# A four-layer transformer block: where and by whom the context is split and normed, and ScalarE for two copies of the self-attentions

**Profiler page.** How to read it: one execution, slowest core, us unless ns; L and a number is a source line. 1 busy time by engine, 2 the same in 40 slices (tenths; PEclk the granted TensorE clock), 3 DMA queues, 4 the chain that set the end, 5 groups by cost and what they waited for, 6 DMA issues and landing times. The chain is left out here.

```text
span 2623.7 us, 36651 instructions
## 1 busy us (share of the span) xinstructions
PE 2089.5 (80%) x12644; PEld 1415.5 (54%) x12644; DVE 1469.3 (56%) x3375; ACT 1215.0 (46%) x2558; POOL 1230.6 (47%) x639
## 2 busy tenths in 40 slices
PE   1778999998777747615999999945699999999957
PEld 1555666664446425503777777633565555555436
DVE  2675777672445359474666666513456565656332
ACT  2553777774225127312666666612245454545412
POOL 1526555530004000000799999950047777777820
PEclk7886999998788669856999999976789999999978
DMA  6000000000113035015000000001400100000010
GB/s 207 1 26 13 1 14 1 1 1 7 30 64 111 8 77 131 15 41 189 1 1 20 20 1 1 1 14 33 110 0 1 26 1 13 13 1 0 1 65 9
DMA packets 54336, 83.55 MB, mean 32 GB/s; under 512 B 30348, under 2 KB 38428, under 8 KB 52464
## 3 DMA queue, kind: packets, MB, share of 16 engines
q1 hardware_dynamic: 54160, 81.30, 10.7%
HBM read 48.05 MB, written 20.64 MB: 26 GB/s over the span
## 5 line engine op out<-in xcount | busy, mean ns | idle before, releaser
L1183 POOL TENSOR_TENSOR l3cross_acc<-l3cross_PT,l3cross_acc 128x1024 f32<-128x1024 f32 (+1 forms) x176 | 417.8, 2374 | 78.4 <-ACT l3cross_PT L1348 55.1
L1183 POOL TENSOR_TENSOR l2cross_acc<-l2cross_PT,l2cross_acc 128x1024 f32<-128x1024 f32 (+1 forms) x176 | 419.5, 2384 | 25.5 <-POOL l2cross_acc L1183 0.4
L1399 DVE TENSOR_REDUCE l3cross_mx<-bank 128x1 f32<-128x400 f32 (+1 forms) x512 | 263.4, 562 | 139.9 <-PE bank L1278 134.0
L1348 ACT ACTIVATE l3cross_PT<-bank 128x512 f32<-128x512 f32 (+1 forms) x416 | 244.9, 599 | 195.2 <-PE bank L1268 184.5
L1006 DVE TENSOR_REDUCE l0cross_mx<-bank 128x1 f32<-128x400 f32 (+1 forms) x512 | 258.8, 565 | 127.4 <-PE bank L931 126.8
L1399 DVE TENSOR_REDUCE l2cross_mx<-bank 128x1 f32<-128x400 f32 (+1 forms) x512 | 267.1, 566 | 95.0 <-PE bank L1278 88.1
L1348 ACT ACTIVATE l2cross_PT<-bank 128x512 f32<-128x512 f32 (+1 forms) x416 | 245.9, 599 | 116.8 <-PE bank L1268 107.8
L974 ACT ACTIVATE l0cross_PT<-bank 128x512 f32<-128x512 f32 (+1 forms) x416 | 228.6, 605 | 109.6 <-PE bank L922 109.2
L1250 PE MATMUL bank<-l3cross_PT,l3cross_raw 128*64 128x512 f32 (+1 forms) x832 | 200.1, 634 | 0.7 <-ACT l3cross_PT L1348 0.7
L931 PE MATMUL bank<-l0cross_K,l0cross_Q 128*128 128x400 f32 (+1 forms) x512 | 184.0, 393 | 9.5 <-POOL l0cross_K L850 8.9
L1278 PE MATMUL bank<-l3cross_hi_lo,l3cross_Qh 128*128 128x400 f32 (+1 forms) x512 | 180.3, 390 | 12.4 <-DVE l3cross_mx L1399 10.9
(11 more groups left out here) (541 smaller groups left out, 4093.1 us busy)
## 6 DMA issues: line engine op xcount, KB each, us to landing
ctx_tok<-split_tok SPq DMA_DIRECT2D x4, 1248.0 KB
l1cross_tok<-ctx_tok SPq DMA_DIRECT2D x4, 1248.0 KB
ctx_tok<-l2split_tok SPq DMA_DIRECT2D x4, 1248.0 KB
l2self_Q<-l2self_HIQ SPq DMA_DIRECT2D x32, 128.0 KB, 2.5
l2self_K<-l2self_HIK SPq DMA_DIRECT2D x32, 128.0 KB, 2.5
ctx_hi_lo<-split_hi_lo SPq DMA_DIRECT2D x4, 801.0 KB
l0cross_hi_lo<-ctx_hi_lo SPq DMA_DIRECT2D x4, 801.0 KB, 4.3
l1cross_hi_lo<-ctx_hi_lo SPq DMA_DIRECT2D x4, 801.0 KB
```

What stands on the lines that cost most here:

```text
L1183: nc.gpsimd.tensor_tensor(o[0:r, :, :], x, y, ALU.add).then_inc(added, 1)
L1348: nc.scalar.activation(PT[0:r, tile % NP, 2 * hp:2 * hp + 2, :].rearrange("p h q -> p (h q)"), p_st[n % 3][0:r, :], ACT.Exp, scale=scale). ...
L1399: nc.vector.tensor_reduce(mx[u % 2][:, j, a, c:c + 1], p_s[s_at % 3][:, 0:CW[c]], AX.X, ALU.max).then_inc(max_done, 1)
```

**Timings so far.**

- time, median of 3 runs: 2618.2 us (2615.36 to 2618.87)
- the profiled execution: time / its span: 2625.43 us / 2623.7 us
- busy share of the span: PE / PEld / DVE / ACT / POOL: 80% / 54% / 56% / 46% / 47%
- granted TensorE clock, mean: 0.879 of full speed
- self-attention of layer 0: its first instruction: at 65.08 us
- cross-attention of layer 0: stretch with all engines at work: 200 to 636 us
- experts of layer 0: first and last load of weights issued: 677.18 and 746.70 us
- layer 2: heads of the self-attention: 955 to 1060 us
- layer 2: norm and split of the context: 1143.5 to 1214 us

**Computes.**

```python
x = x + _L0_xattn_ref(_layernorm(x), ctx_512, ...)   # 16 heads of 8: causal self-attention + attention to the context
x = x + _L0_ffn_ref(_layernorm(x), ...)              # top-2 of 8 experts, silu
x = x + _L1_xattn_ref(_layernorm(x), ctx_512, ctx_512, ...)
...
# layer 2, second attention: the context has a layernorm of its own
xn = _ln(x, lnx_g, lnx_b)
yn = _ln(y, lny_g, lny_b)          # y = ctx_512, over its 64 channels
...
x = x + _L3_xattn_ref(_layernorm(x), ctx_512, ...)
```

**Modification.** It moves the context's work and one engine's copies. At the start, the host passes the context turned (`ctxT`) and by rows (`ctx_rows`), x is the first load, and one stage, `first_norm`, norms and turns x and splits the context into buffers for all four batches: ScalarE rounds the high parts, VectorE and GpSimd subtract the low ones. The stores to DRAM are awaited by the SyncE program of `self_heads`. For layer 2, VectorE takes the moments of the context's rows inside `cross_units` (four row tiles in each of 13 units, `Moments`), which end as lines in DRAM. During the router and the experts of layer 0 these lines are loaded, spread over all partitions, and GpSimd norms and splits the turned context (`ContextNorm`) and SyncE stores it. `load_context`, `split_context` and the load, norm and split in layer 2 are gone. In `cross_units` VectorE makes the first unit's K in GpSimd's place, and items Z, M and V come 1, 1 and 3 ticks later. In `self_heads` ScalarE copies the weighted sums `zs` in both layers, and V in layer 2, in VectorE's place.

In the diff, removed lines of `load_context` and `split_context` are left out, as are sizes, names of semaphores and counts.

```diff
--- before.py
+++ after.py
...
+def first_norm(nc, name, g, x, xn, xnT, ctxT, tok_in, hi_lo, tok, one, ctx, stored):
+
+
+    with Space(nc, name) as s2:
+        stats, mv = s2("stats", [P, NT, 6]), s2("mv", [P, NT, 2])
+        std, rstd = s2("std", [P, NT]), s2("rstd", [P, NT])
+        with stage(nc, name, "moments", "std_done", "step", "turned", "kept", "made", "set_", "hi_done", "lo_done", "tok_hi", "tok_lo") as (
+                block, moments, std_done, step, turned, kept, made, set_, hi_done, lo_done, tok_hi, tok_lo):
             @block.sync
             def _(sp):
...
+                sp.wait_ge(set_, 1)
+                sp.dma_start(ctx.hi_one[:, CC, :], one[:]).then_inc(stored, 16)
                 for b in range(B):
...
+                    sp.wait_ge(hi_done, b + 1)
+                    sp.dma_start(ctx.hi_one[b, 0:CC, :], hi_lo[b][0:CC, :].bitcast(F32)).then_inc(stored, 16)
+                    sp.wait_ge(lo_done, b + 1)
+                    sp.dma_start(ctx.hi_lo[b, :, :], hi_lo[b][:].bitcast(F32)).then_inc(stored, 16)
+                for b in range(B):
                     sp.wait_ge(tok_lo, 2 * b + 2)
...
+                    sp.dma_start(ctx.tok[b, :, :, :], tok[b][:].bitcast(F32)).then_inc(stored, 16)
+
+            @block.gpsimd
+            def _(pool):
+                nc.gpsimd.memset(g.ident[:], 0.0).then_inc(made, 1)
+                pool.wait_ge(made, 1)
+                nc.gpsimd.affine_select(out=g.ident[:], in_=g.ident[:], compare_op=ALU.not_equal, fill=1.0, base=0,
+                                        pattern=[[-1, P]], channel_multiplier=1).then_inc(made, 1)
+                nc.gpsimd.memset(one[:], 1.0).then_inc(set_, 1)
+                for b in range(B):
+                    nc.gpsimd.memset(tok[b][:, :, CC:KA].bitcast(F32), 1.0).then_inc(set_, 1)
+                    nc.gpsimd.memset(tok[b][:, :, 2 * CC:KV].bitcast(F32), 0.0).then_inc(set_, 1)
+                pool.wait_ge(set_, 1 + 2 * B)
+                for b in range(B):
+                    pool.wait_ge(tok_hi, b + 1)
+                    for dst, src in ((slice(KA, 2 * CC), slice(0, CC - 1)), (slice(KV - 1, KV), slice(CC - 1, CC))):
+                        nc.gpsimd.tensor_tensor(tok[b][:, :, dst], tok_in[:, b, :, src], tok[b][:, :, src].bitcast(F32),
+                                                ALU.subtract).then_inc(tok_lo, 1)
 
             @block.tensor
             def _(pe):
...
+                pe.wait_ge(made, 2)
+                for half in range(2):
+                    for n in range(4):
+                        t = half * 4 + n
+                        pe.wait_ge(step, 2 * NT + 1 + t + 1)
+                        mm = nc.tensor.transpose(g.bank[half][:, n * P:(n + 1) * P], xn[:, t, :], g.ident[:])
                     mm.then_inc(turned, 1)
 
             @block.scalar
             def _(act):
...
+                act.wait_ge(moments, 1)
+                nc.scalar.activation(std[:], rstd[:], ACT.Sqrt).then_inc(std_done, 1)
                 for b in range(B):
...
+                    g.ctx_in[b].ready(act)
+                    nc.scalar.copy(hi_lo[b][0:CC, :], ctxT[0:CC, b, :]).then_inc(hi_done, 1)
+                g.tok_in.ready(act)
+                for b in range(B):
+                    nc.scalar.copy(tok[b][:, :, 0:CC], tok_in[:, b, :, :]).then_inc(tok_hi, 1)
 
             @block.vector
             def _(dve):
...
+                g.x_in.ready(dve)
+                for n in range(NT):
+                    nc.vector.bn_stats(stats[:, n, :], x[:, n, :]).then_inc(step, 1)
+                dve.wait_ge(step, NT)
+                for n in range(NT):
+                    nc.vector.bn_aggr(mv[:, n, :], stats[:, n, :]).then_inc(step, 1)
+                dve.wait_ge(step, 2 * NT)
+                nc.vector.tensor_scalar(rstd[:], mv[:, :, 1], EPS, None, ALU.add).then_inc(moments, 1)
+                dve.wait_ge(std_done, 1)
+                nc.vector.reciprocal(rstd[:], std[:]).then_inc(step, 1)
+                dve.wait_ge(step, 2 * NT + 1)
+                for n in range(NT):
+                    nc.vector.tensor_scalar(xn[:, n, :], x[:, n, :], mv[:, n, 0:1], rstd[:, n:n + 1],
+                                            ALU.subtract, ALU.mult).then_inc(step, 1)
+                for half in range(2):
+                    dve.wait_ge(turned, half + 1)
+                    nc.vector.tensor_copy(xnT[:, 0, half * 512:half * 512 + 512], g.bank[half][:]).then_inc(kept, 1)
+                for b in range(B):
+                    dve.wait_ge(hi_done, b + 1)
+                    nc.vector.tensor_tensor(hi_lo[b][CC:2 * CC, :], ctxT[0:CC, b, :], hi_lo[b][0:CC, :].bitcast(F32),
+                                            ALU.subtract).then_inc(lo_done, 1)
+                dve.wait_ge(kept, 2)
+
+
+class Moments:
+
+
+    ROUND = 4
+
+    def __init__(self, nc, sb, raw, dram):
+        self.nc, self.raw, self.dram = nc, raw, dram
+        self.stats, self.mv = sb("cstats", [P, B * CT, 6]), sb("cmv", [P, B * CT, 2])
+        self.std, self.out = sb("cstd", [P, B * CT]), sb("cout", [P, 2, B * CT])
+        self.lines = sb("clines", [2 * B * CT, P])
+
...
+    def take(self, k, sem):
+
+        raw = self.raw.rearrange("p b t c -> p (b t) c")
+        for n in range(k * self.ROUND, min((k + 1) * self.ROUND, B * CT)):
+            r = self.tile(n)
+            self.nc.vector.bn_stats(self.stats[0:r, n, :], raw[0:r, n, :]).then_inc(sem, 1)
+
+    def join(self, k, sem):
+
+        for n in range(k * self.ROUND, min((k + 1) * self.ROUND, B * CT)):
+            r = self.tile(n)
+            self.nc.vector.bn_aggr(self.mv[0:r, n, :], self.stats[0:r, n, :]).then_inc(sem, 1)
+
+
+class ContextNorm:
+
+
+    def __init__(self, nc, g, sb, ctx, src, moments, cols):
+        self.nc, self.g, self.ctx = nc, g, ctx
+        self.n = [sb(f"n{b}", [P, TCE]) for b in range(B)]
+        self.mr = [sb(f"mr{b}", [P, 2, CT * P]) for b in range(B)]
+        self.hi_lo = [sb(f"hi_lo{b}", [P, TCE], F32R) for b in range(B)]
+        self.cols = sb("cols", [P, 2])
+        self.one = sb("one", [B, TCE])
+        for b in range(B):
+            if b == 0:
+                g.ctx_in[b].load(self.cols[:], cols)
+            g.ctx_in[b].load(self.n[b][:], src[b])
+            m = moments.rearrange("k b (o t) -> b o k t", o=1)[b]
+            g.ctx_in[b].load(self.mr[b][:], m.to_broadcast([P, 2, CT * P]))
+
+    def sync(self, sp, normed, stored):
+
+        sp.wait_ge(normed, 1)
+        sp.dma_start(self.ctx.hi_one[:, CC, :], self.one[:]).then_inc(stored, 16)
+        for b in range(B):
+            sp.wait_ge(normed, 1 + 5 * (b + 1))
+            sp.dma_start(self.ctx.hi_one[b, 0:CC, :], self.hi_lo[b][0:CC, :].bitcast(F32)).then_inc(stored, 16)
+            sp.dma_start(self.ctx.hi_lo[b, :, :], self.hi_lo[b][:].bitcast(F32)).then_inc(stored, 16)
+        sp.wait_ge(stored, 16 * (1 + 2 * B))
+
+    def gpsimd(self, pool, normed):
+
+        nc = self.nc
+        nc.gpsimd.memset(self.one[:], 1.0).then_inc(normed, 1)
+        pool.wait_ge(normed, 1)
+        for b in range(B):
+            n, hl, at = self.n[b], self.hi_lo[b], 1 + 5 * b
+            self.g.ctx_in[b].ready(pool)
+            nc.gpsimd.tensor_tensor(n[:], n[:], self.mr[b][:, 0, 0:TCE], ALU.subtract).then_inc(normed, 1)
+            pool.wait_ge(normed, at + 1)
+            nc.gpsimd.tensor_tensor(n[:], n[:], self.mr[b][:, 1, 0:TCE], ALU.mult).then_inc(normed, 1)
+            pool.wait_ge(normed, at + 2)
+            nc.gpsimd.tensor_scalar(n[:], n[:], self.cols[:, 0:1], self.cols[:, 1:2], ALU.mult, ALU.add).then_inc(normed, 1)
+            pool.wait_ge(normed, at + 3)
+            nc.gpsimd.tensor_copy(hl[:], n[:]).then_inc(normed, 1)
+            pool.wait_ge(normed, at + 4)
+            nc.gpsimd.tensor_tensor(hl[CC:P, :], n[CC:P, :], hl[CC:P, :].bitcast(F32), ALU.subtract).then_inc(normed, 1)
+            pool.wait_ge(normed, at + 5)
 
 
...
+                sp.wait_ge(spread, 6)
+                sp.dma_start(moments.dram.rearrange("k b (t p) -> (k b t) p", p=P), moments.lines[:]).then_inc(moments_stored, 16)
...
+                    if u == 0:
+                        continue
...
+                pe.wait_ge(max_done, U * NS)
+                pe.wait_ge(spread, 4)
+                nc.tensor.transpose(p_s[0][0:2 * B * CT, 0:P], moments.out[:].rearrange("p k n -> p (k n)"), g.ident[:]).then_inc(spread, 1)
...
+                act.wait_ge(spread, 2)
+                nc.scalar.activation(moments.std[:], moments.out[:, 1, :], ACT.Sqrt).then_inc(spread, 1)
...
+                dve.wait_ge(evac_done, by_act[1 + len(CW)])
+                dve.wait_ge(q_done, 4)
+                nc.vector.tensor_scalar(KT[:], KF[:, T:T + TCE], mask[:, 1:2], None, ALU.mult).then_inc(first_turn, 1)
+                dve.wait_ge(first_turn, 1)
+                nc.vector.tensor_tensor(Kst[0][:], KF[:, T:T + TCE], KT[:].bitcast(F32), ALU.subtract).then_inc(k_done, 1)
+                moments.clear(measured)
```

(147 more changed lines are left out.)

48 lines of the change are left out of this document (9 added, 39 removed).

**Forecast.** Where work is taken out, only a serial chain was taken to bound the kernel. The terms -78 - 30 - 7 + 5 - 2 + 8 sum to -104, giving 2514 us, range 2498 to 2537.

**Effect.** Faster: a run takes 4.2% less time than it did.

| | before | after |
|---|---|---|
| time, median | 2618.5 us (2615.36 to 2619.26, 4 runs) | 2508.2 us (2503.91 to 2514.12, 4 runs) |
| profiled execution: time / span | 2625.43 / 2623.7 us | 2509.89 / 2508.2 us |
| granted TensorE clock, mean | 0.879 | 0.896 |

The ratio is 0.9582 (95% interval 0.956 to 0.9605): faster by 110 us by the medians, and by 115.5 us between the two profiled executions, of which that of before lay above its median.

A forecast was written before the change was run, and what follows sets the result against it.

The forecast's parts named there:

- Layer 2 was to lose 78 us: Layer 2 before its second attention: the whole 70.5 us and some 8 of 8.95 us of SyncE's load issues go, -78.
- Layer 0's experts were to grow by 8 us: Layer 0's experts: the norm's 10.1 MB of loads take some 32 us, starting perhaps 25 us ahead of the first weights, +8.
- at most 75: GpSimd beside layer 0's experts: the norm's five passes over 1602 elements for four batches take at most 75 us, so it fits.
- The start was to lose 30 us: Start: last input near 20 us, GpSimd's four subtractions add 8, copies a few; heads begin near 35 us, -30.
- The heads of layer 2 were to gain 7 us: Layer 2's heads, DVE busy 90.58 of 105 us: 16 copies of 413 ns and eight of V go to ScalarE, -7.
- The cross-attention of layer 0 was to cost 3 us more: Layer 0's cross-attention: +5 for moments and shifted ticks, less 2 for the first K.
- the +5: First cross-attention, PE busy 398.20 of 436 us: the moments and the shifted ticks together cost 5 us.
- The first K, priced at 2 us: First cross-attention: the first K takes 2 us off the cost of the moments and shifted ticks.

**Why the prediction was right, and where its terms were off.**

The time of 2508.2 us lies 6 us below the forecast of 2514 and inside the range. The main cause is the one named: the norm and split of the context, which stood as a serial stretch in layer 2 with little overlapped, left it, and its new place, GpSimd beside layer 0's experts, hides nearly all of it. With that part alone put back the kernel took 2584.8 us (its four runs 2576.9 to 2598.5) and the stretch 97.0 us instead of 19.7, so it is worth about 77 of the 110 us. In the traces the next largest gains are the shorter start, 26 us, and layer 0's cross-attention, 14 us.

- Layer 2 was to lose 78 us. It lost 79.5: the stretch up to the second attention went from 99.2 to 19.7 us. The reading that nothing overlapped it held.
- Layer 0's experts were to grow by 8 us, since the loads ahead of their weights were to hold TensorE up. They grew by 3.0 us, and shrank to their old 91.4 us with the norm taken out. The mechanism was there and its size was too large: TensorE's first matmul came 6.8 us behind the first issue of weights instead of 3.1. GpSimd's norm took 57 us, where the sum had at most 75, and ended 36 us before the stage did.
- The start was to lose 30 us, by a chain of loads, ScalarE's copies and GpSimd's subtractions ending near 35 us. The size was off by 4 us and the step that failed is what ends the stage: GpSimd was done at 28.6 us, but SyncE issued stores until 38.3, most of them at 1.5 to 2.3 us an issue, with the DMA engines busy 0.98 of the time. With the stores issued in the next stage that stage began at 29.4 us; the median, 2507.4 us, does not show what this is worth, with runs from 2496.7 to 2514.7.
- The heads of layer 2 were to gain 7 us from copies taken off a VectorE that was busy 86% of the stretch. This step failed: time taken off VectorE did not come off the stretch. With the copies back on VectorE its busy time rose by 8.7 us and the stretch stayed the same, 126.6 us instead of 126.9. In the shortest groups of four heads, where VectorE had been without a gap, the time stayed at 5.15 to 5.19 us, because ScalarE's copy waits for TensorE's weighted sum ahead of the next exponentials (1.04 us in such a group, 16 us over the stretch). The Trainium skill, page Perfetto Trace Analysis, section Tensor Engine Instruction, says that ScalarE, VectorE and GpSimd run their instructions strictly in order; the trace agrees, with the exponentials 0.27 us behind the start of the copy that had waited. In layer 0 the same copies cost 2.1 us. Layer 2's stretch even grew by 5 us, from 121.9 at a granted clock of 0.93 to 126.0 us or more at 0.87 to 0.91 in all five changed kernels, wherever the copies were. So the copies are not its cause; the lower clock goes with it, and that it is the cause was not tried.
- The cross-attention of layer 0 was to cost 3 us more and lost 14.2. The step that failed is pricing the shifted ticks as a cost. The ticks place small matmuls in TensorE's order (Z spreads a unit's sums, M turns its maxima into rows, V makes the context's values); they write one PSUM bank in turn, which another engine has to empty in between. Before, TensorE waited 10.8 us in ten waits for ScalarE to empty it ahead of V, and 6.3 us ahead of Z, in 310 us of the steady part. Now V comes five ticks behind M instead of three, and Z three behind the last K instead of two, and of these waits 1.8 us are left. Against that, waits for the exponentials rose from 1.6 to 11.0 us, and the unit still went from 23.85 to 23.33 us. With the old ticks put back it took 23.83 us and the kernel 2519.1 us, 10.8 us more. The moments on VectorE, which the +5 was also for, stand in that kernel too and do not show. The first K, priced at 2 us, gave 5: TensorE's wait for it fell from 8.9 to 3.8 us, as GpSimd's multiply and subtraction had taken 4.34 and 3.56 us and VectorE's took 1.05 and 1.83.
- Layer 1's experts took 7.1 us less, of which the sum knew nothing, though none of their code was changed: TensorE's clock rose some 16 us earlier in that stretch. It did so in all four kernels that have the norm beside layer 0's experts (66.0 to 66.4 us) and in neither of the two that do not (73.4 and 74.2), so the gain goes with the move; why the clock rises earlier stays open. The last section has the rows.

So the two misses of about 12 and 17 us, one on either side, nearly cancelled. That the total came within 6 us is in part luck.

**What to carry to other kernels.**

Work that stands alone on the path can be worth its whole length when it moves beside a stage that leaves its engine idle: here 79.5 us, for 3 us in the new place. What it costs there is read from the first instruction of that stage, not from the moved engine. Taking work off the busiest engine can gain nothing if it goes ahead of another engine's critical instructions in an in-order queue: here it gained nothing in layer 2 and cost 2.1 us in layer 0, though ScalarE was idle for a third of the stretch. And look at the waits of a nearly full TensorE before pricing a shift in the order of its work: here one to three ticks were worth some 10 us, and the instructions added did not show.

**What the runs showed of the hardware.**

A multiply of 128x1602 by a column took GpSimd 4.34 us and VectorE 1.05, and the subtraction of two such tensors 3.56 us and 1.83. The Trainium skill, page GPSIMD Engine Reference, section Engine selection, has GpSimd about twice as slow with two inputs and roughly at line rate with one. The trace agrees on the first (a ratio of 1.9) and differs on the second for this multiply (4.1), where the measurement decides. It is not so of every form with one input: GpSimd's multiply and add of columns in the norm took 1.69 us for the same size. The rows of after (ns: least, median, most) show that the slow one writes fp32r, the rounded form, and the other f32; that this is the cause was not tried.

```profile
L917 POOL TENSOR_SCALAR l0cross_KT<-l0cross_KF,l0a_l0cross_mask x15: 4339/4340/4345, 192.6 to 515.6; 128x1602 fp32r<-128x1602 f32 x15
L1075 DVE TENSOR_SCALAR l0cross_KT<-l0cross_KF,l0a_l0cross_mask x1: 1055/1055/1055, 173.9 to 173.9; 128x1602 fp32r<-128x1602 f32 x1
...
L415 POOL TENSOR_SCALAR l2ctx_n<-l2ctx_n,l2ctx_cols x4: 1681/1687/1695, 645.6 to 688.8; 128x1602 f32<-128x1602 f32 x4
```

SyncE's issue of a store took 0.3 to 0.6 us for the first three stores of the start and 1.5 to 2.3 us for those behind them. The first three were as quick with the DMA engines busy all the time (a share of 1.03 from 10 to 20 us) as with them mostly free (0.27 from 18 to 30 us, where the stores came behind the first stage). So the slow issues go with the stores just ahead of them and not with the busy share alone; that a queue was full is a reading that no row shows.

The clock can outweigh small terms. In layer 1's experts, where the change touched nothing, it rose some 15 us behind the start of the stretch in after, and some 31 us behind it in the kernel before and in the one with layer 2's work put back. Windows of ten us each in these three kernels, in this order, from about 10, 10 and 20 us behind that start:

```profile
875.00:885.00 10.00, 8.25 (x22) 4.55 (x23) 1.76 (x7) 1.36 (x2) 0.00 (x0) 0.50 0.05 12
885.00:895.00 10.00, 10.00 (x25) 4.68 (x23) 2.84 (x10) 2.05 (x3) 0.00 (x0) 0.50 0.06 14
895.00:905.00 10.00, 10.00 (x55) 6.84 (x55) 4.52 (x17) 3.41 (x5) 0.00 (x0) 0.93 0.06 13
```

```profile
840.00:850.00 10.00, 8.25 (x31) 3.92 (x32) 2.16 (x8) 2.72 (x4) 0.00 (x0) 0.75 0.07 16
850.00:860.00 10.00, 10.00 (x54) 6.13 (x54) 5.95 (x23) 2.74 (x5) 0.00 (x0) 1.00 0.06 13
```

```profile
848.90:858.90 10.00, 10.00 (x24) 4.69 (x22) 3.20 (x12) 2.05 (x3) 0.00 (x0) 0.50 0.06 13
858.90:868.90 10.00, 10.00 (x53) 6.41 (x53) 4.32 (x16) 3.41 (x5) 0.00 (x0) 0.93 0.06 13
```

From 20 to 30 us behind the start PE is busy for all ten us in each, yet at 0.50 (1.2 GHz) it gets 24 or 25 matmuls through and at 1.00 (2.4 GHz) 54.
